# Fewer parameter instructions ahead of the first input, and high parts first in the first keys' products

## The chip, the cores and the metric

One Trainium2 chip, all 8 of its cores, each running the same program on its own sequence. The metric is the device time in microseconds of the slowest core. Engines are named as in the profile: PE is TensorE (PEld its weight loads), DVE VectorE, ACT ScalarE, POOL GpSimd, SP the engine that issues most of the other loads.

## The reference, cut to what matters

Four layers with residual sums run one after the other on x (8 sequences of 256 rows, 256 wide); the change is inside the first, an attention with a context:

```
z  = ln(layernorm(x))                                   # ln_w, ln_b
xq = fp8(clip(z / in_scale, -448, 448))                 # one in_scale each for q, qx, k, v
q, qx, k, v = (xq * in_scale) @ w.T * w_scale           # 16 heads of 128 in 8 groups; q, k, qx then layer-normed per head
kx, vx = split(ctx @ w_kv_x.T)                          # 64 rows of context
x += fp8(concat(gqa(q, k, v), gqa(qx, kx, vx)) / smooth) @ wproj.T * scales
```

A mixture-of-experts layer, an int8 attention and a selective adapter follow. They are untouched.

## The kernel before, in words

Each core takes one sequence, in two row tiles of 128 (TT = 2); the width 256 is two contraction tiles (KT = 2). The program is written out by hand, engine by engine: the order of the calls in `scalar`, `vector`, `tensor`, `gpsimd` and `sync` is the order of the instructions on each engine, and semaphores tie them together. Nothing plans or reorders it.

The first stage goes like this. x and the parameters come through SP's queue. GpSimd issues, in this order, the first half of the key weights (`w_k0_in`), the first group's query weights (`w_q_in[0]`, line 223) and the second half of the key weights (`w_k1_in`), and later the value weights and the other queries. VectorE takes the row statistics, derives the scales and shifts for the four inputs (`input_parameters`), writes the normalised rows z (L478) and then all other small parameters (`parameters`, L452 to L463): four input scales, the inverse of smooth, the output scale, the queries' scales and shifts. The last instruction of `parameters`, a copy of one element onto itself, signals `scales_ready`, which ScalarE waits for before its first high part. TensorE meanwhile runs filling products on the identity (`keep_busy`, L58), transposes z into PSUM (L724), and fills again with 13 calls.

Each of the four inputs (keys first, then queries, queries of the context, values) goes through four steps: scaled out of PSUM (`input_scaled`, ScalarE; for the keys' second half VectorE, L493), clipped and rounded to fp8 (`input_rounded`, VectorE, L484 and L486), multiplied by its scale into a high part in fp32r (`input_high`, ScalarE, L295; for the keys' second half VectorE, L500), and the remainder into a low part (`input_low`, VectorE, L514). A product with an input is the sum of the products with its high and its low part: `linear` (L733) takes, for each contraction tile, the high and then the low part. TensorE's order after the filling products is: `keys(0)`, `queries(0)`, `keys(1)`, `context_keys` (L746), `values(0, 0)`, the transposes. `keys(0)` waits for the low parts of the keys' input (`xs_ready`), which come last; `queries(0)` waits for the first group's query weights.

VectorE goes on with statistics of the first keys (`key_statistics`, L523), their variance (L527), statistics of the first queries (L523, `first_query_statistics`), shifts (L540), normalisation (L548) and the statistics of the context's keys (`context_statistics`, also L523, tile a_kx_stats). GpSimd computes the inverse roots between them (L231).

Of the kernel before, what the change touches and what calls it, by code (L numbers as in the profile page):

```python
# [11 lines left out]
ALU = mybir.AluOpType  # L12
# [7 lines left out]
KT = D // 128  # L20
TT = S // 128
# [3 lines left out]
HEAD_SCALE = 1.0 / float(np.sqrt(HD))  # L25
Q_IN, QX_IN, K_IN, V_IN = range(4)
PARAMS = KT * 6 + 6 + 8 + 2 * NH

FP8_SHIFT = 2.0 ** 8
# [4 lines left out]
class Ticks:  # L34
# [5 lines left out]
    def tick(self, instruction):  # L40
        self.count += 1
        return instruction.then_inc(self.semaphore, 1)

    def settle(self):

        self.engine.wait_ge(self.semaphore, self.count)
# [26 lines left out]
def attention_layer0(nc, sem, sb, early_sb, ps, P, work, w_q, xs_parts, x, ctxT, x1, x1_ready, ident, minus_half,  # L73
# [9 lines left out]
    KINDS = (K_IN, Q_IN, QX_IN, V_IN)  # L83
    K_BANKS, CK_BANK, V_BANK, CV_BANKS = ((2, 3), (6, 7)), 4, 5, (5, 4)
# [6 lines left out]
    vin = params[:, 0:KT * 6].rearrange("p (t n) -> p t n", t=KT)  # L91
    sca, vec, smooth = (params[:, first:first + n] for first, n in ((KT * 6, 6), (KT * 6 + 6, 8), (KT * 6 + 14, 2 * NH)))
    inv_smooth = sb("inv_smooth", [128, 2 * NH])
    inv_in = sb("inv_in", [128, 4, KT])
    in_scale = sb("in_scale", [128, 4, KT])
    in_affine = sb("in_affine", [128, 4, KT, 2])
    out_scale = sb("out_scale", [128, 1])
    q_affine = sb("q_affine", [128, 2, 2])
# [5 lines left out]
    xs_hi, xs_lo = xs_parts[:, 0], xs_parts[:, 1]  # L104
# [32 lines left out]
    w_kv = early_sb("w_kv", [128, 2, 2, KT, CHUNK], F32R)  # L137
# [4 lines left out]
    xq = early_sb("xq", [128, 2, KT, S], F16)  # L142
# [17 lines left out]
    def semaphores(names):  # L160
        return [sem("a0_" + name) for name in names.split()]

    (params_in, ctx_in, w_kx_in, w_vx_in, w_k0_in, w_k1_in, w_v0_in, w_v1_in, w_out_in, x_in, consts_ready,
     scales_ready, exp_warmed, blocks_zeroed) = semaphores(
        "params_in ctx_in w_kx_in w_vx_in w_k0_in w_k1_in w_v0_in w_v1_in w_out_in x_in consts_ready scales_ready "
        "exp_warmed blocks_zeroed")
    w_q_in = [sem(f"a0_w_q{g}_in") for g in range(G)]
    (x_var_ready, x_rstd_ready, z_ready, zT_done, affine_ready, y_in_ready, y_half_ready, xq_ready, xs_hi_ready,
# [113 lines left out]
    def scalar(act, beside):  # L282
# [62 lines left out]
            last.then_inc(q_norm0_ready, 1)  # L345

        def first_queries_out():
            act.wait_ge(qT_done, 1)
            nc.scalar.activation(qT[:, 0, 0, :], ps_q[:, 0, :], ACT.Identity, scale=q_affine[:, 0, 0:1],  # L349
                                 bias=q_affine[:, 0, 1:2]).then_inc(qT_ready, 1)  # L350
# [43 lines left out]
        act.wait_ge(zT_done, 1)  # L394
        input_scaled(0)
        input_scaled(1)
        act.wait_ge(scales_ready, 1)
        input_high(0)
        input_scaled(2)
        input_high(1)  # L400
# [34 lines left out]
    def vector(dve, beside):  # L435
# [3 lines left out]
        def input_parameters():  # L439
# [7 lines left out]
                                               spread(inv_in[:, kind], [128, KT, 2]), ALU.mult)  # L447
            last.then_inc(affine_ready, 1)

        def parameters():  # L450
            for kind in range(4):
                tick(nc.vector.tensor_scalar(in_scale[:, kind, :], vin[:, :, 2 + kind], sca[:, kind:kind + 1], FP8_SHIFT,  # L452
                                             ALU.mult, ALU.mult))
            tick(nc.vector.tensor_scalar(inv_smooth[:], smooth, FP8_SHIFT, None, ALU.mult))
            tick(nc.vector.tensor_scalar(out_scale[:], sca[:, 4:5], sca[:, 5:6], FP8_SHIFT, ALU.mult, ALU.mult))
            settle()
            tick(nc.vector.reciprocal(inv_smooth[:], inv_smooth[:]))

            for kind in range(2):
                tick(nc.vector.tensor_scalar(q_affine[:, kind, :], vec[:, 4 * kind:4 * kind + 2], HEAD_SCALE, None,  # L460
                                             ALU.mult))
            settle()
            nc.vector.tensor_copy(in_scale[:, 0, 0:1], in_scale[:, 0, 0:1]).then_inc(scales_ready, 1)  # L463

        def statistics(src):
            for t in range(TT):
# [29 lines left out]

        def first_input_high():
            dve.wait_ge(xq_ready, 1)
            kind, kt = KINDS[0], 1
            tick(nc.vector.tensor_scalar(xs_hi[:, kind, kt, :], xq[:, 0, kt, :], in_scale[:, kind, kt:kt + 1], None,  # L500
                                         ALU.mult))

        def input_rounded(i):
            dve.wait_ge(y_in_ready, i + 1)
# [4 lines left out]
        def input_low(i):  # L509
            dve.wait_ge(xs_hi_ready, i + 1)  # L510
            if i == 0:
                settle()
            for kt in range(KT):
                last = nc.vector.scalar_tensor_tensor(  # L514
                    out=xs_lo[:, KINDS[i], kt, :], in0=xq[:, i % 2, kt, :], scalar=in_scale[:, KINDS[i], kt:kt + 1],
                    in1=xs_hi[:, KINDS[i], kt, :].bitcast(F32), op0=ALU.mult, op1=ALU.subtract)
            last.then_inc(xs_ready, 1)
# [16 lines left out]
        def key_variances(half):  # L534
            variances(k_var[:, half].rearrange("p t g -> p (t g)"),
                      k_stats[:, half].rearrange("p t g n -> p (t g) n")[:, :, 2], k_var_ready)
# [42 lines left out]
        def first_query_statistics(t):  # L579
            dve.wait_ge(q_done, t + 1)  # L580
            for j in range(0, 4, 2):
                pair_statistics(q_stats[:, t, j:j + 2], ps_q[:, t, j * HD:(j + 2) * HD])
# [7 lines left out]
            last.then_inc(q_norm1_ready, 1)  # L590

        def first_queries_out():
            dve.wait_ge(qT_done, 2)
            nc.vector.tensor_scalar(qT[:, 0, 1, :], ps_q[:, 1, :], q_affine[:, 1, 0:1], q_affine[:, 1, 1:2], ALU.mult,
                                    ALU.add).then_inc(qT_ready, 1)
# [59 lines left out]
        dve.wait_ge(params_in, 16)  # L655
        input_parameters()
        normalised()
        parameters()
        first_input_scaled()
        input_rounded(0)  # L660
        first_input_high()
# [6 lines left out]
        input_rounded(3)  # L668
        key_statistics(0, 1)
        key_variances(0)  # L670
        first_query_statistics(0)
        input_low(3)
        key_shifts(0)
# [43 lines left out]
    def tensor(pe, beside):  # L717
# [10 lines left out]
        def linear(out, kind, t, w, done):  # L728

            rows = slice(t * 128, (t + 1) * 128)  # L730
            for kt in range(KT):
                for n, part in enumerate((xs_hi, xs_lo)):
                    last = nc.tensor.matmul(out, part[:, kind, kt, rows], w[:, kt], start=kt + n == 0,  # L733
                                            stop=kt + n == KT)
            if done:
                last.then_inc(done, 1)

        def context_keys():

            pe.wait_ge(ctx_in, 16)  # L740
            pe.wait_ge(w_kx_in, 32)

            pe.wait_ge(y_in_ready, len(KINDS))
            for kt in range(KT):
                for c in range(2):
                    last = nc.tensor.matmul(ps[c * SC:(c + 1) * SC, CK_BANK], ctxT[:, kt, 0],  # L746
                                            w_kvx[:, 0, c, kt], start=kt == 0, stop=kt == KT - 1,
                                            skip_group_check=True)
            last.then_inc(kx_done, 1)
# [14 lines left out]
                                        w_kvx[:, 1, c, kt], start=kt == 0, stop=kt == KT - 1)  # L764
            last.then_inc(vx_done, 1)

        def keys(half):
            pe.wait_ge((w_k0_in, w_k1_in)[half], 16)
            pe.wait_ge(xs_ready, KINDS.index(K_IN) + 1)
            for t in range(TT):  # L770
                linear(ps[:, K_BANKS[half][t]], K_IN, t, w_kv[:, 0, half], k_done)

        def keys_transposed(half):
            pe.wait_ge(k_norm0_ready, half + 1)
# [99 lines left out]

        rows_transposed()
        keep_busy(nc, ps[:, 0], ident, 13)
        keys(0)
        queries(0)
        keys(1)
        context_keys()  # L880
        values(0, 0)
        keys_transposed(0)
# [1221 lines left out]
```

## Time and profile before

| what | value |
|---|---|
| device time, median of 3 runs | 178.94 us (178.75 to 178.99) |
| device time of the profiled execution | 179.14 us |
| its span, slowest core | 177.4 us (cores: 176.4 to 177.4) |
| busy: PE, PEld, DVE, ACT, POOL | 159.7, 140.0, 139.8, 109.8, 53.6 us |
| chain that ended last, by engine | PE 51%, DVE 21%, ACT 13%, DMA 7%, issue 4%, POOL 1% |
| of it the load of w_q | 7% |

The span goes from a core's first instruction to its last; the device time has some work around it. A busy share is an average over stages with different limits. The chain is followed back from the last instruction, at each step to what released it. Start times below are microseconds from the span's start; a bracket at the end of a row says how long the engine sat idle before it and what ended that.

### The profile page before, as it was taken

What the parts mean: (1) busy time and instruction counts of PE and PEld (TensorE: products, weight loads), DVE (VectorE), ACT (ScalarE), POOL (GpSimd) and SP (SyncE); (2) the same over time, 40 slices, a digit from 0 to 9 for tenths busy, and PEclk for the clock granted to TensorE, in tenths of its full rate; (3) what the DMA queues carried; (4) which work ended last, traced back from release to release, by engine and by line L of the source; (5) the groups of instructions that cost most, each with busy time, mean ns of one, the idle gap of its engine ahead of it and who ended that gap; (6) DMA issues with size and microseconds to landing.
All of it is one profiled execution on the core that took longest, in us unless ns stands there. A gap on an engine that the chain in (4) does not pass through costs nothing.

```text
span 177.4 us, 3521 instructions; the slowest of 8 cores (176.4 to 177.4 us)
## 1 busy us (share of the span) xinstructions
PE 159.7 (90%) x1096; PEld 140.0 (79%) x1096; DVE 139.8 (79%) x526; ACT 109.8 (62%) x334; POOL 53.6 (30%) x87
## 2 busy tenths in 40 slices
PE   4987969999999999999999998989999999898770
PEld 4966548579999999989988886989899977597660
DVE  1997887966988879999999898577997769578461
ACT  3293494679898976788896978544555654531410
POOL 7903435273852450805335000020041102000500
PEclk9999999999999999999999999999999999999999
DMA  4989999999996999600000000000000000000001
GB/s 92 205 240 364 325 326 208 163 163 274 320 134 210 334 312 288 232 4 0 2 0 4 0 0 2 4 0 2 0 4 0 0 0 4 0 0 4 0 2 61
DMA packets 6343, 18.99 MB, mean 107 GB/s; under 512 B 1772, under 2 KB 3380, under 8 KB 5812
## 3 DMA queue, kind: packets, MB, share of 16 engines
q0 software_dynamic: 2016, 10.75, 24.0%
q1 hardware_dynamic: 4308, 8.01, 16.1%
q8 instruction: 9, 0.15, 0.3%
q14 instruction: 10, 0.08, 0.2%
HBM read 20.59 MB, written 0.26 MB: 118 GB/s over the span
## 4 chain that ended last, share of the span: by engine, by line
PE 51%; DVE 21%; ACT 13%; DMA 7%; issue 4%; POOL 1%; DVEq 0%; ACTq 0%; POOLq 0%
PE ps L1776 7%; PE ps L733 7%; DMA w_q<-in_w_q 7%; PE ps L1791 5%; ACT a_p L370 4%; PE ps L830 3%; PE ps L857 3%; ACT a_px L372 3%; DVE a_top L627 2%; DVE a_q_stats L523 2%; PE ps L816 2%; PE ps L1827 2%; PE ps L763 2%; DVE work L619 2%; PE ps L844 2%
## 5 line engine op out<-in xcount | busy, mean ns | idle before, releaser
L231 POOL TENSOR_TENSOR a_q_rstd<-a_q_var,minus_half 128x8 f32<-128x8 f32 x8 | 13.3, 1660 | 34.4 <-DVE a_q_var L527 34.4
L370 ACT ACTIVATE a_p<-ps,a_top 128x256 f32<-128x256 f32 x32 | 15.4, 482 | 12.2 <-DVE a_top L628 12.0
L830 PE MATMUL ps<-work 128*128 128x256 f32 x64 | 20.0, 395 | 1.1 <-DVE a_kxT L576 1.1
L1168 POOL TENSOR_TENSOR late_rstd<-late_mv,minus_half 128x1 f32<-128x1 f32 x6 | 3.5, 588 | 52.4 <-DVE late_mv L1429 52.4
L58 PE MATMUL ps<-ident 128*128 128x128 f32 x120 | 16.8, 296 | 2.6 <-POOL ident L256 2.6
L733 PE MATMUL ps<-w_q,xs_parts 128*128 128x256 f32 x128 | 17.5, 289 | 1.3 <-DMA w_q<-in_w_q 1.2
L58 PEld LDWEIGHTS ps<-ident 128*128 128x128 f32 x120 | 16.1, 212 | 3.1 <-POOL ident L256 2.6
L857 PE MATMUL ps<-a_pT,work 128*128 128x256 f32 x64 | 17.4, 394 | 1.1 <-ACT a_pxT L379 1.1
L733 PEld LDWEIGHTS ps<-w_q,xs_parts 128*128 128x128 f32 x128 | 15.9, 190 | 2.6 <-DMA w_q<-in_w_q 1.7
L1776 PE MATMUL ps<-w_q,xs_parts 128*128 128x256 f32 x100 | 17.0, 295 | 0.3 <-issue 0.3
L627 DVE TENSOR_REDUCE a_top<-ps 128x1 f32<-128x256 f32 x32 | 13.4, 419 | 3.9 <-PE ps L831 3.2
L248 POOL TENSOR_SCALAR work<-work,a_q_rstd,a_q_shift 128x128 f32<-128x128 f32 x28 | 14.7, 536 | 2.3 <-DVE a_q_shift L611 2.3
L1776 PEld LDWEIGHTS ps<-w_q,xs_parts 128*128 128x128 f32 x100 | 13.6, 189 | 1.3 <-issue 0.4
L386 ACT ACTIVATE a_y<-ps,a_inv_smooth 128x256 bf16<-128x256 f32 x32 | 13.7, 497 | 1.0 <-PE ps L859 1.0
L831 PEld LDWEIGHTS ps<-a_kxT,work 128*128 128x128 f32 x64 | 12.1, 190 | 1.7
L857 PEld LDWEIGHTS ps<-a_pT,work 128*128 128x128 f32 x64 | 10.9, 190 | 2.4 <-ACT a_pxT L379 1.5
L637 DVE TENSOR_SCALAR a_p<-a_p,a_total 128x256 f32<-128x256 f32 x32 | 11.3, 354 | 1.1
L1243 ACT ACTIVATE late_th<-ps,late_half 128x128 f32<-128x128 f32 x18 | 6.6, 368 | 7.3 <-PE ps L1776 5.4
L830 PEld LDWEIGHTS ps<-work 128*128 128x128 f32 x64 | 9.7, 192 | 1.3 <-ACT work L349 1.3
L1791 PE MATMUL ps<-late_down,late_hT 128*128 128x256 f32 x36 | 10.7, 384 | 0.0
L378 ACT ACTIVATE a_pT<-ps 128x512 f32<-128x512 f32 x16 | 10.1, 632 | 0.9 <-PE ps L845 0.9
L831 PE MATMUL ps<-a_kxT,work 128*128 128x64 f32 x64 | 10.6, 247 | 0.0
(240 smaller groups left out, 409.5 us busy)
## 6 DMA issues: line engine op xcount, KB each, us to landing
w_q<-in_w_q POOLq DMA_DIRECT2D x8, 512.0 KB, 14.9
late_up<-in_up SPq DMA_DIRECT2D x1, 2304.0 KB, 15.3
w_q<-in_up POOLq DMA_DIRECT2D x1, 2304.0 KB, 11.9
a_w_kv<-in_w_kv POOLq DMA_DIRECT2D x4, 512.0 KB, 13.0
a_w_kvx<-in_w_kvx SPq DMA_DIRECT2D x4, 512.0 KB, 9.6
a_w_out<-in_w_out POOLq DMA_DIRECT2D x1, 2048.0 KB, 19.6
late_down<-in_down SPq DMA_DIRECT2D x1, 1152.0 KB, 18.0
late_w_kv<-in_a_wkv SPq DMA_DIRECT2D x1, 512.0 KB, 8.9
```

The lines of the kernel that those rows point to most:

```text
L58: nc.tensor.matmul(bank[:, 0:128], ident[:], ident[:], start=True, stop=True)
L231: nc.gpsimd.tensor_tensor(out, var, minus_half[0:rows, 0:columns], ALU.pow).then_inc(ready, 1)
L248: last = nc.gpsimd.tensor_scalar(q_norm[:, 0, cols], q_raw[:, g % 2, 0, cols], q_rstd[:, 0, j:j + 1], q_shift[:, j:j + 1], ALU.mult, ALU.add)
L370: nc.scalar.activation(p[:, s, t], ps_s[:, t, 0:S], ACT.Exp, bias=top[:, s, t, 0:1], accum_out=total[:, s, t, 0:1])
L386: last = nc.scalar.activation(y[:, i % 2, part * S:(part + 1) * S], ps_o[i][:, part, :], ACT.Copy, scale=inv_smooth[:, c:c + 1])
L627: nc.vector.tensor_reduce(top[:, s, t, 0:1], ps_s[:, t, 0:S], AX.X, ALU.max, negate=True)
L733: last = nc.tensor.matmul(out, part[:, kind, kt, rows], w[:, kt], start=kt + n == 0, stop=kt + n == KT)
L830: nc.tensor.matmul(ps_s[:, t, 0:S], qT[:, g % 2, 0, rows], kT[:, g, :], start=True, stop=True)
L831: nc.tensor.matmul(ps_s[:, t, S:S + SC], qT[:, g % 2, 1, rows], kxT[:, g % HALF_G, g // HALF_G], start=True, stop=True).then_inc(scores_do ...
L857: nc.tensor.matmul(ps_o[i][:, 0, :], v[:, k, cols], pT[:, s, k, :], start=k == 0, stop=k == TT - 1)
L1776: last = nc.tensor.matmul(ps[:, up_bank(u), 0:2 * HID], rows_part[:, t, kt], up_part[:, kt], start=kt + n == 0, stop=kt + n == KT + len(pa ...
L1791: nc.tensor.matmul(ps[:, SUM_BANKS[t], 0:D], hT[:, s], down[:, e], start=u % NE == 0, stop=u % NE == NE - 1).then_inc(down_done, 1)
```

## The change

On VectorE `parameters()` is split. The four input scales become `input_scales()`, in its old place, and signal a semaphore of their own (`in_scales_ready`), for which ScalarE's first high part and VectorE's first high part now wait. The rest of `parameters()` moves behind the first keys' variance and ahead of the first queries' statistics; the copy of one element goes, and the queries' scales and shifts signal `scales_ready`, for which the first queries' output on ScalarE and VectorE waits. VectorE's first high part signals `xs_half_ready`.

On TensorE `keys(0)` becomes `first_keys()`: it waits for both halves of the high parts and takes, for each row tile, the two products with the high parts and then, after the wait for the low parts, the two with the low parts. `keys(1)` becomes `second_keys()`, without the wait for the input. The loads and their order stay.

```diff
 def first_queries_out():                                  # ScalarE; the same line on VectorE
+    act.wait_ge(scales_ready, 1)
...
-        act.wait_ge(scales_ready, 1)
+        act.wait_ge(in_scales_ready, 1)
         input_high(0)
...
+        def input_scales():
+            for kind in range(4):
+                last = nc.vector.tensor_scalar(in_scale[:, kind, :], vin[:, :, 2 + kind], sca[:, kind:kind + 1],
+                                               FP8_SHIFT, ALU.mult, ALU.mult)
+            last.then_inc(in_scales_ready, 1)
+
         def parameters():
-            for kind in range(4):
-                tick(nc.vector.tensor_scalar(in_scale[:, kind, :], vin[:, :, 2 + kind], sca[:, kind:kind + 1], FP8_SHIFT,
-                                             ALU.mult, ALU.mult))
             tick(nc.vector.tensor_scalar(inv_smooth[:], smooth, FP8_SHIFT, None, ALU.mult))
             tick(nc.vector.tensor_scalar(out_scale[:], sca[:, 4:5], sca[:, 5:6], FP8_SHIFT, ALU.mult, ALU.mult))
             settle()
             tick(nc.vector.reciprocal(inv_smooth[:], inv_smooth[:]))
 
-            for kind in range(2):
-                tick(nc.vector.tensor_scalar(q_affine[:, kind, :], vec[:, 4 * kind:4 * kind + 2], HEAD_SCALE, None,
-                                             ALU.mult))
-            settle()
-            nc.vector.tensor_copy(in_scale[:, 0, 0:1], in_scale[:, 0, 0:1]).then_inc(scales_ready, 1)
+            tick(nc.vector.tensor_scalar(q_affine[:, 0, :], vec[:, 0:2], HEAD_SCALE, None, ALU.mult))
+            settle()
+            nc.vector.tensor_scalar(q_affine[:, 1, :], vec[:, 4:6], HEAD_SCALE, None, ALU.mult
+                                    ).then_inc(scales_ready, 1)
...
         normalised()
-        parameters()
+        input_scales()
         first_input_scaled()
...
         key_variances(0)
+        parameters()
         first_query_statistics(0)
...
+        def first_keys():
+
+            pe.wait_ge(w_k0_in, 16)
+            pe.wait_ge(xs_hi_ready, 1)
+            pe.wait_ge(xs_half_ready, 1)
+            for t in range(TT):
+                for n, part in enumerate((xs_hi, xs_lo)):
+                    if n:
+                        pe.wait_ge(xs_ready, 1)
+                    for kt in range(KT):
+                        last = nc.tensor.matmul(ps[:, K_BANKS[0][t]], part[:, K_IN, kt, t * 128:(t + 1) * 128],
+                                                w_kv[:, 0, 0, kt], start=kt + n == 0, stop=kt + n == KT)
+                last.then_inc(k_done, 1)
```

## Rows read from the trace of the kernel before

**Rows 1.** The list of cores: span and mean granted TensorE clock.

```profile
core 0: 177.4 us, clock 0.998
core 1: 177.2 us, clock 0.996
...
core 5: 176.4 us, clock 0.996
```

**Rows 2.** Chain of waits of core 0: start us, us, what held it.

```profile
2.46 12.28 DMA w_q<-in_w_q
...
14.78 4.04 PE ps L733 x24
18.82 1.89 PE ps L746 x8
```

**Rows 3.** VectorE's timeline of core 0: start us, us, line, operation [idle before].

```profile
7.49 0.18 DVE L454 TENSOR_SCALAR a_inv_smooth<-a_params 128x32 f32<-128x32 f32 x1
...
8.38 0.54 DVE L493 TENSOR_SCALAR a_y_in<-ps,a_in_affine 128x256 bf16<-128x256 f32 x1
8.96 0.29 DVE L484 TENSOR_SCALAR a_clipped_in<-a_y_in 128x512 f16<-128x512 bf16 x1
...
10.41 0.88 DVE L514 SCALAR_TENSOR_TENSOR xs_parts<-a_xq,a_in_scale,xs_parts 128x256 fp32r<-128x256 f16 x2
...
15.50 0.17 DVE L527 TENSOR_SCALAR a_k_var<-a_k_stats 128x8 f32<-128x8 f32 x1
16.50 0.76 DVE L523 BATCH_NORM_STATS2 a_q_stats<-ps 128x6 f32<-128x256 f32 x2 [0.83 <-PE ps L733]
...
20.74 0.77 DVE L523 BATCH_NORM_STATS2 a_kx_stats<-ps 128x6 f32<-128x256 f32 x2 [0.47 <-PE ps L746]
```

**Rows 4.** VectorE's timeline of core 1 (two rows) and of core 5 (the last).

```profile
17.76 0.16 DVE L540 SCALAR_TENSOR_TENSOR a_k_shift<-a_k_stats,a_k_rstd 128x4 f32<-128x4 f32 x1 [0.35 <-POOL a_k_rstd L231]
...
20.52 0.77 DVE L523 BATCH_NORM_STATS2 a_kx_stats<-ps 128x6 f32<-128x256 f32 x2 [0.46 <-PE ps L746]
...
19.78 0.77 DVE L523 BATCH_NORM_STATS2 a_kx_stats<-ps 128x6 f32<-128x256 f32 x2
```

**Rows 5.** TensorE's timeline of core 0.

```profile
2.56 4.45 PE L58 MATMUL ps<-ident 128*128 128x128 f32 x22 [2.56 <-POOL ident L256]
...
7.60 3.07 PE L58 MATMUL ps<-ident 128*128 128x128 f32 x26
11.44 2.11 PE L733 MATMUL ps<-a_w_kv,xs_parts 128*128 128x512 f32 x8 [0.77 <-DVE xs_parts L514]
14.78 2.16 PE L733 MATMUL ps<-w_q,xs_parts 128*128 128x256 f32 x16 [1.24 <-DMA w_q<-in_w_q]
16.78 2.04 PE L733 MATMUL ps<-a_w_kv,xs_parts 128*128 128x512 f32 x8
```

**Rows 6.** ScalarE's timeline of core 0.

```profile
7.87 1.66 ACT L288 ACTIVATE a_y_in<-ps,a_in_affine 128x256 bf16<-128x256 f32 x3 [5.58 <-PE ps L724]
9.68 0.51 ACT L295 ACTIVATE xs_parts<-a_xq,a_in_scale 128x256 fp32r<-128x256 f16 x1 [0.15 <-DVE a_xq L486]
```

**Rows 7.** Core 0's two key-weight loads: each issue on GpSimd, then issue to landing.

```profile
1.34 0.76 POOL L219 DMA_DIRECT2D a_w_kv<-in_w_kv  x1 [0.30 <-POOL ident L253]
...
DMA to landing us min/median/max: 7.7/7.7/7.7
...
3.02 0.54 POOL L219 DMA_DIRECT2D a_w_kv<-in_w_kv  x1
...
DMA to landing us min/median/max: 13.6/13.6/13.6
```

**Rows 8.** Core 2's last products and a stretch after them; a stretch of core 0.

```profile
171.48 1.13 PE L1893 MATMUL ps<-late_back,late_chosenT 128*128 128x256 f32 x4 [0.47 <-ACT late_chosenT L1302]
...
174.40:174.60 0.20, 0.00 (x0) 0.00 (x0) 0.00 (x0) 0.00 (x0) 0.00 (x0) 0.50 0.78 261
...
10.67:14.78 4.11, 2.11 (x8) 1.43 (x9) 3.93 (x13) 3.03 (x7) 0.00 (x0) 1.00 0.95 316
```

In a stretch the columns are its bounds and length, the busy time of PE, PEld, DVE, ACT and POOL with the number of instructions, the granted clock (1.00 is 2.4 GHz), the DMA share and GB/s.

More of the change, by code:

```diff
@@ L163, in attention_layer0 @@
     (params_in, ctx_in, w_kx_in, w_vx_in, w_k0_in, w_k1_in, w_v0_in, w_v1_in, w_out_in, x_in, consts_ready,
-     scales_ready, exp_warmed, blocks_zeroed) = semaphores(
+     scales_ready, in_scales_ready, xs_half_ready, exp_warmed, blocks_zeroed) = semaphores(
         "params_in ctx_in w_kx_in w_vx_in w_k0_in w_k1_in w_v0_in w_v1_in w_out_in x_in consts_ready scales_ready "
+        "in_scales_ready xs_half_ready "
         "exp_warmed blocks_zeroed")
@@ L498, in first_input_high @@
             dve.wait_ge(xq_ready, 1)
+            dve.wait_ge(in_scales_ready, 1)
             kind, kt = KINDS[0], 1
-            tick(nc.vector.tensor_scalar(xs_hi[:, kind, kt, :], xq[:, 0, kt, :], in_scale[:, kind, kt:kt + 1], None,
-                                         ALU.mult))
+            nc.vector.tensor_scalar(xs_hi[:, kind, kt, :], xq[:, 0, kt, :], in_scale[:, kind, kt:kt + 1], None,
+                                    ALU.mult).then_inc(xs_half_ready, 1)
         def input_rounded(i):
@@ L511, in input_low @@
             if i == 0:
-                settle()
+                dve.wait_ge(xs_half_ready, 1)
             for kt in range(KT):
@@ L592, in first_queries_out @@
         def first_queries_out():
+            dve.wait_ge(scales_ready, 1)
             dve.wait_ge(qT_done, 2)
@@ L765, in context_values, with second_keys @@
             last.then_inc(vx_done, 1)
-        def keys(half):
-            pe.wait_ge((w_k0_in, w_k1_in)[half], 16)
-            pe.wait_ge(xs_ready, KINDS.index(K_IN) + 1)
+        def second_keys():
+            pe.wait_ge(w_k1_in, 16)
             for t in range(TT):
-                linear(ps[:, K_BANKS[half][t]], K_IN, t, w_kv[:, 0, half], k_done)
+                linear(ps[:, K_BANKS[1][t]], K_IN, t, w_kv[:, 0, 1], k_done)
         def keys_transposed(half):
@@ L876, in tensor @@
         keep_busy(nc, ps[:, 0], ident, 13)
-        keys(0)
+        first_keys()
         queries(0)
-        keys(1)
+        second_keys()
         context_keys()
```

## The prediction

> **What bounds the kernel now.** I read the list of cores first. The eight spans lie between 176.4 and 177.4 us [rows 1], and the time is that of the slowest. The span of core 0 is 177.4 us, its device time 179.14 us, so 1.74 us lie around it; the median of the runs shown, 178.94, stands 0.20 below this execution.
>
> Then the chain of waits of core 0. Its first stage isn't held by compute: from 2.46 to 14.74 it is the load of the first query weights, then TensorE's query and key products and the context keys (4.04 and 1.89 us) up to 20.72 [rows 2]. VectorE's first statistics on the context keys start at 20.74, after 0.47 us of idling [rows 3]. That start orders the cores. Taken from the span, it leaves 156.66 us on core 0 (20.74), 156.68 on core 1 (20.52) and 156.62 on core 5 (19.78) [rows 1, 3, 4]. So the rest takes the same everywhere, within 0.06 us, and the question is whether the change moves that one start on the slowest core.
>
> Then the engines of core 0 one by one, around the edit. On TensorE the filling products end at 10.67, the first keys start at 11.44 after 0.77 us of waiting for the first low parts (L514), they end at 13.55, and the next products wait 1.24 us for the query weights [rows 5]. This second wait is the point: whatever makes the first keys end sooner makes it longer.
>
> **The change, part by part.**
>
> *Parameters taken out of VectorE's front.* From L454 to the start of the first scaled input it is 8.38 - 7.49 = 0.89 us [rows 3]: the four scale instructions stay, the other five and the copy go. What is late next: the transposes. ScalarE, which waits for nothing but them, starts on them at 7.87 [rows 6]. So VectorE starts at 7.87 in place of 8.38 and gains 0.51, not 0.89. The clipping, which also needs ScalarE's first activation, moves from 8.96 to about 8.46.
>
> *ScalarE then holds it.* Its three activations run from 7.87 to 9.53 as before, and only then does it make its high half, now at 9.68 [rows 6]. It gains 0.15, so that half ends at about 10.04 instead of 10.19. VectorE's first low parts need it: from 10.41 they come to about 10.10, a gain of 0.31, and last 0.88 us [rows 3]. They end at 10.98. Of 0.89 us taken off the front, 0.31 arrive.
>
> *High parts first.* TensorE may start on the high halves at 10.04, but the filling products end at 10.67 [rows 5]: that is the start. Two of four products of the first row tile, at 2.11 / 8 = 0.26 us each, end at 11.2; the lows are there by then (10.98, and 0.15 us more as between 10.41 + 0.88 and 11.44: 11.13). So the eight products run on without a gap to 10.67 + 2.11 = 12.78, in place of 13.55. Their weights landed 7.7 us after their issue at 1.34, at 9.0 [rows 7], so they don't hold it. Gain 0.77 us at that point.
>
> *Where the 0.77 us go.* Query weights: same instruction, same place in GpSimd's program, ahead of which nothing moves; they land at 14.74 as before [rows 2]. The wait ahead of the queries grows from 1.24 to 2.00 us. On the path: 0.00. Even if those weights landed earlier, the second half of the key weights, issued at 3.02 and landed 13.6 us later, at 16.62 [rows 7], would let the next keys start only 0.16 us sooner than 16.78 [rows 5].
>
> *Parameters put back.* They come between the key variance (15.50 to 15.67) and the first query statistics, which on core 0 wait 0.83 us for TensorE until 16.50 [rows 3]. The gain of VectorE up to there is between 0 and 0.31, since later inputs again wait for ScalarE. So 0.89 us end between 16.25 and 16.56: in the idle time, or 0.06 past it. Cover if that runs out: the 0.47 us of idling before 20.74. Path: 0.00. Behind them on the queue are the query statistics, the last lows and the key shifts; GpSimd's power and ScalarE's key normalisation wait for these.
>
> *On cores where the query weights came early* the query statistics wait for nothing, and the 0.89 us push them. Core 1 idles 0.35 us before the key shifts, so 0.89 - 0.35 = 0.54 go on, and 0.46 before the context statistics, so these come 0.08 late: 20.60 against 20.52, still below core 0's 20.74 [rows 4]. I take no gain in front there. Core 5 has no idling before the context statistics [rows 4]; with core 1's wait before its key shifts it loses the whole 0.54, a span of 176.94, still under 177.4 [rows 1]. The slowest core is not one of these.
>
> *New semaphores and waits.* The wait for the queries' scales on ScalarE and VectorE moves to the first queries' output, which needs the queries' statistics, normalisation and transposes first and so comes long after the scales, done by 16.6. TensorE's extra waits are for things that have happened. The trace has no row for a satisfied wait. The nearest is the 0.15 us between the lows and the first keys, a wait that ended last, so the bounds are 0 and 0.15 us each; I take 0, since none of them stands on the path (on VectorE, 0.15 would be covered by the same 0.47 us). No DMA moves, on SP's queue or on GpSimd's.
>
> Sum against the profiled execution: 179.14 + 0 (load) + 0 (VectorE) = 179.14; against the median, **178.94**. I say 178.9.
>
> One thing in this part can cost: the longer wait. Over the stretch from 10.67 to 14.78 TensorE was busy 2.11 us with the granted clock at 1.00, its 2.4 GHz level [rows 8]. After the change it is busy as long, but in one piece, with all 2.00 us of rest behind it. The Trainium skill, "Perfetto Trace Analysis", section Matmul Optimizations, says that the engine scales its power with how much it is used, so that products should stand back to back; by it the change, which lengthens a rest, could cost the rival's 1.85 us below, and by the row of the first wait nothing.
>
> **The rivals.**
>
> *The clock falls in the longer wait (slower).* For it: at the end of core 2's span the last products end at 171.48 + 1.13 = 172.61, and the granted clock is at 0.50 (1.2 GHz) from 174.4, 1.8 us later [rows 8]. The predicted rest is 2.00. Against it: before that fall TensorE had done only pieces with waits of about half a microsecond between them, while here 5 us of unbroken work come first; and 1.24 us left the clock alone. Price: at the start, when TensorE comes from rest, 22 filling products take 4.45 us; at the later pace of 3.07 / 26 they would take 2.60, so 1.85 are lost [rows 5], all on the path behind 14.78. Time 178.94 + 1.85 = 180.8. It decides from a rest somewhere between 1.24 and 1.8 us, and only in runs where a core's query weights land as late as here. That core is the slowest already, so one is enough.
>
> *VectorE becomes the bound (slightly slower).* If the loads come so early that no core waits for them, the pushed parameters decide: up to 0.54 us, by the core 5 reading, 179.5; at half of it 179.2. It begins when core 0's weights land over 0.14 us (20.74 - 20.60) earlier. Against it: core 5, which is nearly free of loads, would give 176.4 + 1.74 = 178.1 if all cores were like it, and the unprofiled runs stand at 178.75 to 178.99, so they wait for loads too.
>
> *The gain comes through (faster).* The first keys end 0.77 us sooner, and if something other than the load kept the queries, the time is 178.94 - 0.77 = 178.2. The Trainium skill, the same page, section Optimization Strategies, advises speeding up whatever engine TensorE idles for; by it TensorE's 0.77 us wait for VectorE would be the thing to remove. Against it stand the rows: TensorE then idles for a DMA. The bound by the second load, 0.16 us, would still count as no change.
>
> **How the numbers follow.** A measurement of this kernel can tell about 0.2% (0.36 us) from no change. The forecast, no movement, gets 0.74: both ends of it rest on rows of the slowest core. The clock gets 0.14: its point of decision lies near the predicted rest, but it must hit most of the runs to move a median. VectorE gets 0.06, half of it within 0.2%, and the gain 0.06. So faster 0.06, same 0.74 + 0.03 = 0.77, slower 0.14 + 0.03 = 0.17. The range has to hold 0.8: the forecast with the scatter of landings (the runs shown span 0.24 us), and the VectorE rival. That is 178.5 to 179.4, which leaves out the clock and the larger gain, 0.2 together.
>
> **What would show it.** Right: first keys start near 10.7 and end near 12.8; the wait for the query weights grows to about 2 us on the latest core; the five parameter instructions stand between key variance and query statistics, and query statistics on core 0 start near 16.5; the context statistics of the slowest core start within 0.2 us of 20.7; the rest is still 156.7. Cores with early weights get later by up to half a microsecond, so the spans of the eight draw together. Wrong: a granted clock under 1.00, or 128-column products at the early pace, between 14 and 20 us (the clock rival); a slowest core whose context statistics wait for nothing on TensorE (the VectorE rival); a load that lands nearer its issue (the gain).

## The result and the profile after

The changed kernel takes 179.03 us (median of 22 runs) against 178.77 for the kernel before, measured beside it 22 times: a ratio of 1.0016, 95% interval 1.0009 to 1.0024. That is 0.26 us (about 0.29 by the ratio) slower, inside the range that was given and smaller than the 0.2% taken as no change, but not zero. The forecast was no movement; the cause of the small loss was not among its cases. That 179.03 lies so near the forecast 178.9 is partly luck of the base: the 178.94 that it started from is the median of three runs, and 22 runs of the kernel before give 178.77.

First the list of cores of the profiled execution after (178.96 us, 177.24 of it span). Against [rows 1] the eight lie closer together, 176.7 to 177.2, as forecast:

```profile
core 0: 176.8 us, clock 0.991
core 1: 177.2 us, clock 0.996
...
core 5: 177.0 us, clock 0.995
```

TensorE's timeline of core 0, which answers to [rows 5], and two stretches of it (columns as in [rows 8]):

```profile
10.42 2.17 PE L755 MATMUL ps<-a_w_kv,xs_parts 128*128 128x512 f32 x8
13.91 2.18 PE L740 MATMUL ps<-w_q,xs_parts 128*128 128x256 f32 x16 [1.33 <-DMA w_q<-in_w_q]
15.93 2.02 PE L740 MATMUL ps<-a_w_kv,xs_parts 128*128 128x512 f32 x8
```

```profile
12.59:13.91 1.32, 0.00 (x0) 0.00 (x0) 1.32 (x5) 0.85 (x2) 0.00 (x0) 1.00 1.06 332
13.91:20.00 6.09, 6.09 (x33) 4.08 (x34) 5.78 (x23) 2.42 (x6) 3.15 (x2) 1.00 1.10 326
```

The first keys (L755) follow the filling products without a wait and are over at 12.59. Then the queries wait for their weights, as forecast; these landed at 13.87 in this execution where they had landed at 14.74, so the wait is 1.33 us and not 2.00. The clock stays at 1.00 (2.4 GHz) in the rest and behind it.

VectorE's timeline of core 1, which answers to [rows 4]:

```profile
8.60 0.54 DVE L497 TENSOR_SCALAR a_y_in<-ps,a_in_affine 128x256 bf16<-128x256 f32 x1 [1.02 <-PE ps L731]
...
15.87 0.17 DVE L459 TENSOR_SCALAR a_inv_smooth<-a_params 128x32 f32<-128x32 f32 x1
...
16.69 0.76 DVE L528 BATCH_NORM_STATS2 a_q_stats<-ps 128x6 f32<-128x256 f32 x2
...
18.14 0.16 DVE L545 SCALAR_TENSOR_TENSOR a_k_shift<-a_k_stats,a_k_rstd 128x4 f32<-128x4 f32 x1
...
20.36 0.76 DVE L528 BATCH_NORM_STATS2 a_kx_stats<-ps 128x6 f32<-128x256 f32 x2
```

The parameters take 16.69 - 15.87 = 0.82 us in front of the query statistics (0.89 were counted), and from there to the context statistics VectorE idles nowhere. In the chains of waits after, seven of eight cores come to the context statistics through VectorE, and only core 0 through the load of w_q. The latest context statistics start at 20.37 us.

Up to here the slowest core starts no later than before (20.74). The time is lost behind that start. Span less start gave 156.64 to 156.73 us on the eight cores before, mean 156.68; after it gives 156.83 to 156.97, mean 156.89: **+0.21 us in the mean, 0.12 to 0.28 core by core**, in a part of the program that the diff does not touch. Followed along the span, core 1's instructions run 0.18 us ahead of before's up to 86 us and 0.05 behind them from 90 us on. Here is the chain of waits of core 1 there (start us, us, what held it), before and then after:

```profile
86.22 0.03 DVE a_cat L486
86.25 0.17 issue
86.43 0.31 DVE a_q_stats L523
86.74 0.03 issue
...
89.09 0.20 DVE xs_parts L1642
89.29 0.31 issue
89.60 0.42 DVE a_top L627
```

```profile
86.04 0.04 DVE a_cat L490
86.07 0.40 issue
86.47 0.09 DVE a_q_stats L528
86.55 0.26 issue
...
89.12 0.53 issue
89.65 0.42 DVE a_top L633
```

"issue" is time for which the chain finds nothing that VectorE waited for. It need not be idle time, and most of it here isn't. VectorE's timeline of core 1 shows what ran under it, before and then after:

```profile
86.22 0.29 DVE L486 TENSOR_SCALAR a_cat<-a_clipped 128x512 uint16<-128x512 uint16 x1
86.43 1.41 DVE L523 BATCH_NORM_STATS2 a_q_stats<-work 128x6 f32<-128x256 f32 x4
...
89.00 0.69 DVE L1642 TENSOR_TENSOR xs_parts<-late_up,w_q 128x512 fp32r<-128x512 f32 x1
89.60 0.42 DVE L627 TENSOR_REDUCE a_top<-ps 128x1 f32<-128x256 f32 x1
```

```profile
86.04 0.29 DVE L490 TENSOR_SCALAR a_cat<-a_clipped 128x512 uint16<-128x512 uint16 x1
86.47 1.43 DVE L528 BATCH_NORM_STATS2 a_q_stats<-work 128x6 f32<-128x256 f32 x4
...
89.05 0.68 DVE L1662 TENSOR_TENSOR xs_parts<-late_up,w_q 128x512 fp32r<-128x512 f32 x1
89.65 0.42 DVE L633 TENSOR_REDUCE a_top<-ps 128x1 f32<-128x256 f32 x1
```

Before has no pause here: the statistics start at 86.43, while the a_cat runs until 86.51, and the a_top starts at 89.60, while xs_parts runs until 89.69. After has one pause: the a_cat is over at 86.33 and the statistics start at 86.47, which is 0.43 us behind the start of the a_cat in place of 0.21. From the statistics to the a_top it is 3.17 us before and 3.18 after, so the longer "issue" pieces there (0.26 for 0.03 us, 0.53 for 0.31) cost nothing. From the a_cat to the a_top it is 89.60 - 86.22 = 3.38 us before and 89.65 - 86.04 = 3.61 after, and the other seven cores show the same within 0.02 us. VectorE is the chain in this stretch, so its 0.22 us are paid in full. Nothing else is lost: set against the context statistics, and averaged over the eight cores, VectorE's instructions stand within 0.02 us of before from 28 us up to that a_cat, and 0.20 to 0.21 us behind it from the statistics to the end.

### The profile page after: what moved, and what is told of

It reads as the page before. It is cut to its first block, busy times and chain, and to the rows that moved or that the text cites. A ratio compares the mean times of both kernels' runs of the same rounds, so it can differ in the third digit from the quotient of the medians.

```text
span 177.2 us, 3522 instructions; the slowest of 8 cores (176.7 to 177.2 us)
## 1 busy us (share of the span) xinstructions
PE 160.8 (91%) x1096; PEld 141.1 (80%) x1096; DVE 139.5 (79%) x525; ACT 109.6 (62%) x334; POOL 53.6 (30%) x87
## 4 chain that ended last, share of the span: by engine, by line
PE 51%; DVE 27%; ACT 13%; issue 5%; POOL 1%; DVEq 0%; ACTq 0%; POOLq 0%
PE ps L1796 7%; PE ps L740 5%; PE ps L1811 5%; PE ps L58 4%; ACT a_p L372 4%; PE ps L850 3%; PE ps L877 3%; DVE a_q_stats L528 3%; ACT a_px L374 3%; DVE a_top L633 2%; PE ps L836 2%; PE ps L1847 2%; PE ps L784 2%; DVE xs_parts L519 2%; DVE work L625 2%
## 5 line engine op out<-in xcount | busy, mean ns | idle before, releaser
L58 PE MATMUL ps<-ident 128*128 128x128 f32 x120 | 17.7, 306 | 2.6 <-POOL ident L257 2.6
L58 PEld LDWEIGHTS ps<-ident 128*128 128x128 f32 x120 | 16.9, 221 | 3.1 <-POOL ident L257 2.6
```

The source lines that it names most:

```text
L58: nc.tensor.matmul(bank[:, 0:128], ident[:], ident[:], start=True, stop=True)
```

## The experiments

What could a change near 16 us do to 86 us? The change takes one instruction away from VectorE (the copy) and adds two waits, which are instructions too (for `in_scales_ready` and for `scales_ready`); the trace has 595 records of VectorE for 594, such waits included. So everything behind 25 us stands one place later in VectorE's program. The theories, as the expectations name them:

- **P**: a pause of VectorE that moves with the place of its instructions in its program. P1: any further instruction costs (in the later runs: the count theory). P2: the place decides (the position theory).
- **S**: the first stage lost it, with the parameters ahead of the query statistics.
- **L**: the loads hold the slowest core, and differ from run to run.

The results in one table. "More" is how many VectorE instructions stand ahead of 86 us against the kernel before. "Stretch" is from that a_cat to that a_top on core 1. "Rest" is the mean over eight cores of span less start of the context statistics, in one profiled execution. "Mean span" is the mean over all cores of 10 to 21 timed runs; for the kernel before it was 176.66 to 176.69 in three sets of 28 to 35 runs. Each time stands beside that of before on the same chip.

| kernel | more | us (before) | ratio, 95% interval | stretch | rest | mean span |
|---|---|---|---|---|---|---|
| before | 0 | | | 3.38 | 156.68 | 176.67 |
| after | 1 | 179.03 (178.77) | 1.0016 [1.0009, 1.0024] | 3.61 | 156.89 | 177.03 |
| e1, before and one more | 1 | 178.93 (178.68) | 1.0013 [1.0003, 1.0022] | 3.62 | 156.98 | 176.91 |
| e2, after and one less | 0 | 178.79 (178.68) | 1.0012 [0.9992, 1.0033] | 3.38 | 156.64 | 176.74 |
| e3, high parts first alone | 0 | 178.78 (178.68) | 0.9996 [0.9985, 1.0006] | 3.39 | 156.64 | 176.64 |
| e5, parameters spread | 1 | 179.00 (178.68) | 1.0027 [1.0010, 1.0045] | 3.62 | 156.91 | 176.90 |
| e4, e5 and one less | 0 | 178.77 (178.73) | 1.0005 [0.9985, 1.0025] | 3.39 | 156.70 | 176.64 |
| e6, before and two more | 2 | 178.90 (178.73) | 1.0016 [0.9995, 1.0037] | 3.39 | 156.89 | 176.88 |
| e7, before and one less | -1 | 178.70 (178.73) | 0.9996 [0.9984, 1.0008] | 3.38 | 156.69 | 176.65 |
| e9, one more, past 100 us | 0 | 178.88 (178.78) | 1.0009 [0.9998, 1.0021] | 3.39 | 156.77 | 176.78 |
| e10, after and one more | 2 | 179.01 (178.78) | 1.0010 [1.0001, 1.0019] | 3.38 | 156.88 | 177.01 |
| e11, before and three more | 3 | 179.11 (178.78) | 1.0013 [1.0001, 1.0024] | 3.38 | 156.95 | 176.96 |
| e12, one more on ScalarE | 0 | 178.91 (178.78) | 1.0004 [0.9995, 1.0013] | 3.38 | 156.79 | 176.81 |

**One VectorE instruction more, without the change.** A copy of one column into a tile that nobody reads, at about 24 us:

```diff
+    spare = sb("spare", [128, 1])
...
         keys_out(0)
+        tick(nc.vector.tensor_copy(spare[:], vec[:, 0:1]))
         first_queries_out()
```

> The kernel before with one useless VectorE instruction (a copy of one element into a spare tile) in VectorE's idle time ahead of the first queries' output, near 24 us. Nothing else changes. Theory P (a pause that moves): the changed kernel has one VectorE instruction more than before in the stretch from 86 to 89 us, and its pauses there grow by 0.22 us, on the path; so this one shows the same: the first stage as before, the time from the context statistics to the end of the span 156.9 us instead of 156.7, device time +0.2 us (ratio 1.001). Theory S (the first stage: the parameters ahead of the query statistics make VectorE the bound there): 156.7 as before, ratio 1.000.

The kernel before with nothing of the change but one instruction more shows after's pause and its loss (a part of e1's loss, just under 0.1 us, has to do with the tile; it is told below). VectorE's timeline of core 1, 0.43 us from the a_cat to the statistics:

```profile
85.69 0.29 DVE L487 TENSOR_SCALAR a_cat<-a_clipped 128x512 uint16<-128x512 uint16 x1
86.12 1.43 DVE L524 BATCH_NORM_STATS2 a_q_stats<-work 128x6 f32<-128x256 f32 x4
...
89.31 0.42 DVE L628 TENSOR_REDUCE a_top<-ps 128x1 f32<-128x256 f32 x1
```

**One instruction less, with the change.** The two instructions for the queries' scales and shifts become one:

```diff
-            tick(nc.vector.tensor_scalar(q_affine[:, 0, :], vec[:, 0:2], HEAD_SCALE, None, ALU.mult))
...
-            nc.vector.tensor_scalar(q_affine[:, 1, :], vec[:, 4:6], HEAD_SCALE, None, ALU.mult
-                                    ).then_inc(scales_ready, 1)
+            nc.vector.tensor_scalar(q_affine[:], vec.rearrange("p (k n) -> p k n", k=2)[:, :, 0:2], HEAD_SCALE, None,
+                                    ALU.mult).then_inc(scales_ready, 1)
```

> The changed kernel with the two instructions for the queries' scales and shifts made one, so that VectorE's program has one instruction less and stands in the stretch from 86 to 89 us where it stood before the change. Theory P: from the context statistics to the end 156.7 us again, device time 0.2 us under the changed kernel, ratio to before 1.000. Theory S: the VectorE chain of the first stage gets 0.1 us shorter and no more, the rest stays at 156.9, ratio 1.001.

The stretch is 3.38 us again and the rest 156.64. With e1 this settles where the 0.21 us of the rest come from: not from what was moved, but from the count of instructions ahead. The time, 178.79, is too uncertain by itself; of the 0.36 us that after's mean span lies above before's, 0.29 are gone.

**High parts first alone.** The kernel before with `first_keys` and `second_keys`; the parameters stay in front.

```diff
-        keys(0)
+        first_keys()
         queries(0)
-        keys(1)
+        second_keys()
```

> The kernel before with the high-parts-first order of the first keys alone; the parameters stay in front. Both theories: the first keys start earlier by up to 0.5 us where the filling products leave room, the wait for the query weights grows by as much, nothing behind it moves, the rest is 156.7 us, ratio 1.000 (0.999 to 1.001). Were the first keys on the path, 0.5 us less, ratio 0.997.

Nothing measurable. TensorE's timeline of core 6 shows the order at work, with the lows still late, and what it comes to: a wait for weights a little later.

```profile
10.41 0.70 PE L748 MATMUL ps<-a_w_kv,xs_parts 128*128 128x512 f32 x2
11.34 1.67 PE L748 MATMUL ps<-a_w_kv,xs_parts 128*128 128x512 f32 x6 [0.23 <-DVE xs_parts L514]
...
15.78 2.13 PE L733 MATMUL ps<-a_w_kv,xs_parts 128*128 128x512 f32 x8 [0.25 <-DMA a_w_kv<-in_w_kv]
```

Its slowest core, 2, starts its context statistics at 20.54, in a chain that is the load of the second key weights and then TensorE:

```profile
3.02 13.44 DMA a_w_kv<-in_w_kv
16.50 2.13 PE ps L733 x8
18.62 1.89 PE ps L760 x8
20.54 0.77 DVE a_kx_stats L523 x2
```

**The parameters spread, out of the statistics' way.** The changed kernel, with the queries' scales ahead of `first_queries_out` and the inverse of smooth and the output scale past 30 us; as many VectorE instructions as after. Then the same with one less.

```diff
         key_variances(0)
-        parameters()
         first_query_statistics(0)
...
         keys_out(0)
+        query_scales()
         first_queries_out()
...
             if n == -1:
+                smooth_scales()
                 query_shifts(1)
```

> The changed kernel with the moved parameters spread over later idle time of VectorE: the queries' scales ahead of the first queries' output (idle 0.65 us there), the inverse of smooth and the output scale ahead of the second group's shifts (idle 1.1 us there). As many VectorE instructions as in the changed kernel. Theory P: the context statistics of the slowest core come no later than TensorE's context keys let them, a gain of 0 to 0.2 us in the first stage, but the rest stays at 156.9 us, so ratio to before 1.000 to 1.001. Theory S: the whole loss goes, ratio 1.000 or below, rest 156.7.

> The changed kernel with its parameters spread over later idle time and the queries' two scale instructions made one: as many VectorE instructions as before. Theory P: rest 156.7 us, and in the first stage no core's context statistics wait for VectorE's parameters; the slowest core is held by a load, so ratio to before 0.999 to 1.000. Theory S (the parameters were what cost): ratio under 0.999.

The first has after's pause and its rest; the second has neither. (The intervals of their ratios overlap; the mean spans, 176.90 and 176.64, tell them apart.) So moving the parameters to a better place does not remove the loss, and removing an instruction does. What the place itself costs is seen only in the mean span, over all cores of the timed runs: e5 is 0.23 above before, as much as its rest (+0.23). After is 0.36 above, with a rest of +0.21, so some 0.15 us are left for its first stage on an average core; e2, after's first stage without the pauses, keeps 0.07 above before with a rest 0.04 below, some 0.11, and e10 below, which has after's first stage too, some 0.11. The same difference is -0.06 to 0.01 in e1, e6 and e11, which have the first stage of before. S holds for the average core, at 0.1 to 0.15 us, and hardly for the slowest, which sets the time.

**How many more, and where.** Two and three copies at e1's place, after with the copy, one less in before, the copy behind the attention's last step, and an activation of one column on ScalarE instead:

```diff
+        tick(nc.vector.tensor_copy(spare[:, 0:1], vec[:, 0:1]))
+        tick(nc.vector.tensor_copy(spare[:, 1:2], vec[:, 0:1]))
...
             beside(n)
+        tick(nc.vector.tensor_copy(spare[:], vec[:, 0:1]))
         return result
...
+        nc.scalar.activation(spare[:], vec[:, 0:1], ACT.Identity)
```

> The kernel before with two useless VectorE instructions in the same idle time. Theory P1 (any instruction more costs once): rest from context statistics to the end 156.9 us, as with one. Theory P2 (the pause depends on where the program stands): the rest differs from that of one more, either back near 156.7 or further up (157.1), with the pauses between 85 and 94 us in other places.

> The kernel before with the two instructions for the queries' scales and shifts made one, where they stand, ahead of the first input: one VectorE instruction less than before. P1: the rest is 156.7 or a little less, the first stage gains 0 on the slowest core. P2: the rest can go either way, 156.4 to 156.9. Device time within 0.3 us of before.

> The kernel before with the same useless VectorE copy, but behind the last of the attention's steps, past 100 us, where run e1_before_one_more had it near 24 us. Position theory: what counts is how many instructions stand ahead of a place in VectorE's program, so the stretch from 86 to 94 us keeps its pauses of before (0.20 and 0.33 us after the two waits, not 0.42 and 0.56), and only places behind the copy can move, by the 0.1 us that e1 showed between 132 and 141 us; the rest of the span behind the context statistics is 156.7 to 156.8 us. Count theory (a longer VectorE program costs, wherever the instruction is): 156.9 to 157.0.

> The changed kernel with the useless copy of e1, so two VectorE instructions more than before. Position theory: the pauses of run e6_before_two_more, which had two more as well: 0.42 and 0.56 us after the waits near 86.5 and 89.5 us go back to about 0.2 and 0.33, and some 0.2 us come up at 132, 140 and 168 us instead; rest 156.8 to 156.9. Count theory, each instruction adding what the first did: rest 157.1, time over 179.2.

> The kernel before with three useless copies at the place of e1. Position theory says only that the pauses sit elsewhere again, with a rest between 156.6 and 157.1 us (by e1 156.98 with one, by e6 156.89 with two). Count theory: more than with two, 157.1 or over.

> The kernel before with one useless activation of one column on ScalarE, at about the place where e1 has its copy on VectorE. If the pause belongs to VectorE's own program, VectorE's gaps at 86 to 94 us are those of before (0.20 and 0.33 us) and the rest is 156.7 us, but for what the instruction itself may cost on ScalarE (under 0.2 us). If any engine's extra instruction moves it, the gaps are 0.42 and 0.56 and the rest 156.9.

One instruction less changes nothing (e7). Two more bring the stretch at 86 us back to 3.38, on the kernel before and on after alike, and on all eight cores. VectorE's timeline of core 1 of e10, again 0.20 us from the a_cat to the statistics:

```profile
85.66 0.29 DVE L491 TENSOR_SCALAR a_cat<-a_clipped 128x512 uint16<-128x512 uint16 x1
85.86 1.42 DVE L529 BATCH_NORM_STATS2 a_q_stats<-work 128x6 f32<-128x256 f32 x4
...
89.04 0.42 DVE L634 TENSOR_REDUCE a_top<-ps 128x1 f32<-128x256 f32 x1
```

Yet the rest of e6 and e10 is as long as after's. With the gaps taken in program order, both lose 0.12 us at two instructions near 167 us (0.06 each) and just under 0.1 us between 132 and 145 us. With three more the rest is 156.95, and near 167 us there is a pause of after's size: 0.41 us from the start of late_norm to that of the next instruction, where before has 0.21. VectorE's timelines of core 1, e11 and then before:

```profile
166.53 0.17 DVE L1590 SCALAR_TENSOR_TENSOR late_norm<-ps,late_zz 128x16 f32<-128x16 f32 x1 [1.81 <-PE ps L1882]
166.94 0.25 DVE L1594 RECIPROCAL late_slope_over<-late_norm 128x16 f32<-128x16 f32 x1 [0.23 <-DVE late_norm L1590]
```

```profile
167.27 0.17 DVE L1586 SCALAR_TENSOR_TENSOR late_norm<-ps,late_zz 128x16 f32<-128x16 f32 x1 [1.81 <-PE ps L1878]
167.48 0.25 DVE L1590 RECIPROCAL late_slope_over<-late_norm 128x16 f32<-128x16 f32 x1
```

So the loss doesn't add up with the count, as P1 has it (e10 was to take over 179.2 and took 179.01). A copy behind the stretch leaves it at 3.39 (e9), and so does an instruction on ScalarE (e12): what counts at 86 us is VectorE's own program ahead of it, as P2 has it.

The traces also tell the place. Count VectorE's records, one for each instruction, in the order of its program, with the waits that are instructions of their own. In after, e1 and e5 the late instruction, the first of the statistics, is the 316th. In e11 the late one is the 572nd, and in e6 and e10 the late two are the 572nd and the 573rd. It is so on all eight cores. These are two fixed places of the program, 256 instructions apart, and a further instruction only shifts what stands there. Whether that costs time depends on what VectorE has to do just then. These statistics have two such waits. In before the 316th place falls between the two, as in after, and the second wait comes 0.48 us after the first; in e6 the place falls on the first, and the second comes 0.13 us after it. So something comes some 0.35 us late in before too, but the statistics, 0.42 us each, are running meanwhile. Near 167 us VectorE has just waited 1.81 us for TensorE; there 0.20 us are lost when the place is the first instruction behind late_norm (e11), 0.12 when it is the second (e6, e10), and nothing when it is the third (after, e1). The two waits of core 1, which stand under DVEq, VectorE's instruction sequencer (the row ends with their number, 21 ns each, and the starts of the first and the last), before and then e6:

```profile
L52 DVEq EVENT_SEMAPHORE  x2: 21/21/21, 86.2 to 86.7; - x2
```

```profile
L52 DVEq EVENT_SEMAPHORE  x2: 21/21/21, 85.4 to 85.5; - x2
```

In one thing the position theory was too simple. The loss of just under 0.1 us between 132 and 145 us comes in e1, e6, e9, e10, e11 and in e12 as well, where VectorE's program is the one of before. What all six share is the spare tile, which after doesn't have; e1's rest is 0.09 longer than after's by it. Whether the tile does it by moving the addresses of others wasn't tried.

**Does the load hold the start?** e4 with the loads of the context's key weights held until the first key weights have landed, so that the query weights come earlier:

```diff
+        sp.wait_ge(w_k0_in, 16)
         context_in(0, w_kx_in)
```

> The one before this, with SP holding the context-key weights (1 MB) until the first half of the key weights has landed. Theory L (the slowest core is held by loads that share the bandwidth): the first query weights land 0.5 to 2 us earlier than 13.4 to 14.7 us, the context-key weights later; if these land by 17.5 us the slowest context statistics start near 19.7 us in place of 20.4, ratio 0.996; if they land later than 18.5 us they become the wait, ratio 1.00 or more. If loads are not what holds the slowest core: no change in its start beyond 0.1 us.

184.75 us, a ratio of 1.0325 [1.0299, 1.0351]. TensorE's timeline of core 0, and stretches of it:

```profile
14.94 2.02 PE L743 MATMUL ps<-a_w_kv,xs_parts 128*128 128x512 f32 x8
19.56 3.39 PE L770 MATMUL ps<-a_w_kvx,ctxT 128*64 128x512 f32 x8 [2.60 <-issue]
```

```profile
16.90:19.56 2.66, 0.06 (x1) 0.03 (x1) 2.28 (x8) 1.51 (x4) 1.51 (x2) 1.00 1.05 328
19.56:23.00 3.44, 3.44 (x9) 0.92 (x9) 0.01 (x1) 0.00 (x0) 0.24 (x1) 0.55 1.08 336
```

The queries no longer wait for a load, and the second keys of core 0 begin at 14.94, where after has 15.93, but now the context's weights are late by more: on core 0 their second half lands 11.6 us after its issue at 7.82, and over the eight cores the context statistics start between 22.99 and 26.05. The DMA share is 1.05 here and was 1.06 in after's wait: what one load gains another pays here. The rest is 156.65, so a start that comes late moves the span by itself and changes nothing behind it. And the eight context products, after 2.60 us of rest, take 3.39 us in place of 1.94, with the granted clock at 0.55 (1.2 GHz for nearly all of it).

None of the twelve is faster than the kernel before; e3 and e7, the lowest ratios, can't be told from it.

## Why the prediction was wrong, point by point

- **The step that failed** is the second paragraph's: "the rest takes the same everywhere", and with it that "the question is whether the change moves that one start". Taken from three cores of one kernel, 156.66 us was read as a constant that the change would leave alone. For a given program it is nearly one: before, after and e2 each keep it within 0.15 us over eight cores, others spread by up to 0.34 (e7). But it is not one across kernels: after's mean is 0.21 longer, by one pause of 0.22 us near 86 us, and that is most of the 0.26 lost.
- **New semaphores and waits** are the term of the sum that was mis-sized. Their bounds were 0 and 0.15 us each, at the place where they stand, and 0 was taken. There the two waits, less the copy, cost nothing visible, and the trace does have rows for waits that stand as instructions of their own: 21 ns each on VectorE (the rows of L52 above). Their price came 70 us later: as one instruction more, they put the first of four statistics at a place where VectorE's next instruction comes late, in a stretch in which VectorE is the chain (0.22 us; e1, e2). The trace of before could have shown that a wait comes late there (0.48 us behind the other), but not that it would cost anything: VectorE was busy throughout.
- **The front.** Forecast 0.51 us by core 0, and core 0 has it: its first scaled input starts at 7.88 against 8.38 [rows 3]. On core 1 the four transposes take 1.06 us, in before as in after, for 0.66 on core 0. VectorE waits 1.02 us for them and starts at 8.60, where before it started at 8.59. The gain there is nothing, which the sum didn't say. (On cores 2 and 4 the transposes took 0.60 us in the execution before and 1.06 in this one, and VectorE starts later than before.)
- **The first keys**, forecast 10.67 to 12.78, ran from 10.42 to 12.59 on core 0, without a gap, and the wait for the query weights took the gain. Right. The page "Perfetto Trace Analysis" of the Trainium skill, section Optimization Strategies, advises optimizing the engines that TensorE waits for and that block the critical path. VectorE was the first of these and not the second: e3 and after shortened or removed TensorE's wait for it, and no gain came of it, so the trace agrees with the advice as far as its second condition goes.
- **Parameters put back:** 0.82 us for 0.89, core 1's context statistics at 20.36 for 20.60. Core 0's query statistics start at 15.97, where 16.5 had been forecast, as its weights landed early. Right in kind. VectorE became what most cores wait for, and so the prediction's own sign of the VectorE rival was met: on the slowest core (core 2, 177.24 us) the context statistics wait for nothing on TensorE. The timed runs put 0.1 to 0.15 us on the average core. As the rival's price on the slowest core, put at up to 0.54 us, this can't be told from nothing; e5, which takes the parameters out of the way, keeps the loss, so that the rival's direction came true mostly by another cause.
- **The clock** did not fall. The longest rest was 1.33 us, as the weights landed early in this execution. e8 shows the rival's mechanism to be real: after 2.60 us of rest the products went at 1.2 GHz for nearly all of their time, and 3.39 - 1.94 = 1.45 us were lost, where 1.85 had been estimated. With the sentence of the Trainium skill on products that should stand back to back ("Perfetto Trace Analysis", section Matmul Optimizations) the traces agree for the rest of 2.60 us, and for that of 1.33 us they show no price.

What stays open is what the pause is. That it comes at two fixed places of VectorE's program, 256 instructions apart, speaks for something in the supply of instructions. The trace lists one packet of an instruction queue between 86 and 87.5 us on core 1 of after, of e1, and of e2, which has no pause, so that doesn't tell. No run took the cause itself away.

## What to carry to other kernels

When spans are compared, take the start of the stage that orders the cores from each core's span, in both kernels: if the remainder has moved on all cores alike, the loss lies where nobody edited. The chain's "issue" pieces say where to look there; what was idle is read from the engine's timeline, as an "issue" piece can lie over work that goes on. For differences of 0.1 to 0.3 us a control is needed: the kernel before with a useless instruction, or the new one with two merged into one, tells a change's own effect from that of a shifted program. And where the slowest core varies with loads, the mean span over all cores tells more than the maximum: it stayed at 176.66 to 176.69 us for the kernel before in three sets of runs, and moved by 0.36 with after.

## What the runs showed of the hardware that was not expected

- One small VectorE instruction, idle time around it, lengthened a stretch 60 us later by 0.23 us on all eight cores (3.38 to 3.61 us); with two or three the stretch was back and another place had grown. One less, or one on ScalarE, did nothing to it.
- The instructions that came late stood at two fixed places of VectorE's program, the 316th and the 572nd record (in two kernels the 573rd as well), 256 apart, in six kernels and on all their cores. In before, VectorE's running work covered the first of them.
- A tile of one or a few columns that nobody reads goes with just under 0.1 us between 132 and 145 us, in six kernels of six.
- TensorE's clock stayed at 2.4 GHz through a rest of 1.33 us and was at 1.2 GHz for nearly all of the products behind one of 2.60 us; the eight context products then took 3.39 us in place of 1.94.
